# Copies into the stacked layout in smaller groups, with a third buffer for the split images

## The chip, the cores and the metric

One Trainium2 chip, eight NeuronCores. Each core runs the same program on its own 16 of 128 images; the cores exchange nothing. The metric is device time in microseconds of the slowest core. The engines are called TensorE (PE; PEld for its weight loads), VectorE (DVE), ScalarE (ACT), GpSimd (POOL) and SyncE (SP, which here only issues DMA transfers).

## The reference

```python
def _gn(v, G=32, eps=1e-5):                     # 128 channels, 32 groups of 4
    g = v.reshape(B_, G, C_ // G, H_, W_)
    m = jnp.mean(g, axis=(2, 3, 4), keepdims=True)
    s = jnp.var(g, axis=(2, 3, 4), keepdims=True)
    return ((g - m) / jnp.sqrt(s + eps)).reshape(v.shape)
...
yc = _dwconv(xc, cen_tensor)                    # 32 channels, 3x3
yh = _dwconv(xh, dir_tensor[:, None, :])        # 24 channels each, 5 taps on a line
yv = _dwconv(xv, dir_tensor[:, :, None])
yd1 = _dwconv(xd1, dir_tensor[:, :, None] * eye)
yd2 = _dwconv(xd2, dir_tensor[:, :, None] * eye[:, ::-1])
out_cen = mix(cen2cen, yc) + mix(par2cen, yh + yv) + mix(dia2cen, yd1 + yd2)
od_cen = mix(cen2dir, yc)
out_dirs = [od_cen + mix(dir2dir, t) for t in (yh, yv, yd1, yd2)]
...
x = x + _L0_conv_ref(_gn(x), ...)               # x: 128 x 128 x 48 x 48, float32
```

Each image of 128 channels and 48 x 48 pixels is normalised by groups of four channels, convolved channel by channel, mixed over the channels and added to itself.

## The kernel before

A core has 16 images, m = 0 to 15 (`B` = 16). An image lies with its channels on the 128 partitions and is worked on in five chunks of rows, four of 10 rows (480 pixels) and one of 8 (384), `NCH` = 5; chunk t = 5m + c counts through all images, `T` = 80. Loads and stores move an image in two halves: the long half, chunks 0 to 2 (720 KB), and the short half, chunks 3 and 4 (432 KB). `images` holds eight images (`XR`).

One chunk goes through these steps. VectorE measures it (L508) once its half is loaded; from five chunks follow scale and bias (`chain`, with small matmuls on TensorE, L742 and L750). ScalarE normalises it twice: to float32 (`xn_piece`, L420) and to float16, the high part in `split` (L426, counted by `hi_made`). GpSimd subtracts the two, which gives the low part in `split` (`low_part`, L371, counted by `lo_made`). `split` has `NR` = 2 image buffers. DMA copies then bring an image's `split` into `stacked`, a layout in which the partitions of a tile hold the high part twice (copies 0 and 1) and the low part once (copy 2), `COPIES` = 3, and four channels of a group lie side by side. `stacked` has `ER` = 3 image buffers. TensorE convolves a chunk by 36 matmuls of 32 columns (`conv`, L718), ScalarE and VectorE bring the result out of PSUM as high and low part (L442, L599), TensorE mixes three chunks later (`mix`, 12 matmuls, L731), VectorE adds the image (L606, counted by `added`), and SyncE stores each half.

Every engine's order is written out by hand. TensorE: `conv(t)`, then `mix(t-3)`; the first `conv` of an image waits for all its copies (`wait_stacked`). ScalarE at step t: `y_hi(t)`, then `normalise` up to chunk t + 11 (`normalised`; a table sets the first 14 steps). The first chunk of image m waits in `place_free` for the copies of image m - `NR`, since it overwrites their buffer.

A copy is issued by `stack_copy(eng, m, copy, part, done)`: it waits for the free `stacked` buffer (`y_made`), for all five high parts of image m (copies 0 and 1) or its low parts (copy 2), and starts the DMA. Each copy has three parts by channels: part 0 (16 groups, 300 KB) from SyncE's queue, parts 1 and 2 (8 groups each, 150 KB) from GpSimd's. Images 0 and 1 are stacked by another way, `stack_first`.

SyncE runs through steps t in this order: the copies of an image m whose `normalised_step(m)` was the step before (all three), the store of a half that falls on t, the load of a half that falls on t (`LOAD_AHEAD` = 22 steps ahead for the long half, two steps later for the short). A store at step t waits for `added` of t - 4; a load of image 8 on waits for the store that frees its place. GpSimd does the five low parts of an image and then `stack_rest(m)`, its six copies.

Of the kernel before, what the change touches and what calls it, by code (L numbers as in the profile page):

```python
# [47 lines left out]
NCH = len(ROWS)  # L48
# [16 lines left out]
COPIES = 3  # L65
# [2 lines left out]

XN = 3
XR = 8  # L70
NR, ER = 2, 3
YR, OR = 4, 3
YS = 6
Y_SCALE = 16.0
# [32 lines left out]
def build(nc, x_in, tables_in, out):  # L107
    B = x_in.shape[0]
    T = B * NCH
# [4 lines left out]
    with ctx:  # L114
# [6 lines left out]
        def sem(name):  # L121
            return ctx.enter_context(nc.semaphore(name))
# [61 lines left out]
        hi_made = sem("hi_made")  # L184
        lo_made = sem("lo_made")
        first_lo_made = sem("first_lo_made")
        stack_loaded = [sem(f"stack_loaded{s}") for s in range(ER)]
        first_stacked = [[sem(f"first_stacked{m}_{h}") for h in range(2)] for m in range(2)]
        rest_loaded = [sem(f"rest_loaded{s}") for s in range(ER)]
# [4 lines left out]
        added = sem("added")  # L194
# [4 lines left out]
        def xn(t):  # L199

            return pixels(images[:, XR - 1, :], t) if t < NCH else xn_piece[:, t % XN, 0:ROWS[t % NCH] * HW]
# [9 lines left out]
        def wait(eng, s, count):  # L211
            if count > 0:
                eng.wait_ge(s, count)

        def wait_low(eng, t):

            if t in VECTOR_LOW:
                eng.wait_ge(first_lo_made, VECTOR_LOW.index(t) + 1)
            else:
                eng.wait_ge(lo_made, t + 1 - len([v for v in VECTOR_LOW if v < t]))  # L220
# [11 lines left out]
        def normalised(t):  # L232

            return NORMALISED[t] if t < len(NORMALISED) else min(T, t + NORM_AHEAD)
# [9 lines left out]
        def normalised_step(m):  # L244

            return min(t for t in range(-1, T) if normalised(t + 1) >= NCH * (m + 1))
# [8 lines left out]
        def stack_copy(eng, m, copy, part, done):  # L255

            n, e = m % NR, m % ER
            eng.wait_ge(stack_zeroed[e], ZEROED[e])
            wait(eng, y_made, NCH * (m - ER + 1))
            if copy < 2:  # L260
                eng.wait_ge(hi_made, NCH * (m + 1))
            else:
                wait_low(eng, NCH * m + NCH - 1)
            a, b = PARTS[part]
            eng.dma_start(stacked[SLOTS * a + copy:SLOTS * (b - 1) + copy + 1:SLOTS, e, :, BASE:BASE + SPAN],  # L265
                          split[SLOTS * a:SLOTS * b, n, copy // 2, 0:SPAN]).then_inc(done, 16)
# [4 lines left out]
        def _(sp):  # L271
            def half(ap, h):
                first, last = HALVES[h]
                return ap[:, ROW0[first] * HW:(ROW0[last] + ROWS[last]) * HW]

            def load(m, h):
                if m == XR - 1:
                    wait_low(sp, NCH - 1)
                    sp.wait_ge(first_lo_made, len(VECTOR_LOW))

                wait(sp, stored[m % XR][h], 16 * (m // XR))
                sp.dma_start(half(images[:, m % XR, :], h), half(x_d[m, :, :], h)).then_inc(loaded[m % XR][h], 16)

            def store(m, h):
                sp.wait_ge(added, NCH * m + HALVES[h][1] + 1)
                sp.dma_start(half(out_d[m, :, :], h), half(images[:, m % XR, :], h)).then_inc(stored[m % XR][h], 16)
# [33 lines left out]
                    stack_first(1, copy, h)  # L320
            for t in range(T + STORE_LAG):
                for m in range(2, B):
                    if t == normalised_step(m) + 1:
                        for copy in range(COPIES):
                            stack_copy(sp, m, copy, 0, stack_loaded[m % ER])
                for m in range(B - 1):
                    for h in range(2):
                        if t == NCH * m + HALVES[h][1] + STORE_LAG:
                            store(m, h)
                for m in range(LOADED, B):  # L330
                    for h in range(2):
                        if t == max(0, NCH * m - LOAD_AHEAD) + 2 * h:
                            load(m, h)

            for c in range(NCH):
# [10 lines left out]
        def _(pool):  # L346
# [14 lines left out]
            def low_part(t):  # L361
                m, c = divmod(t, NCH)


                pool.wait_ge(hi_made, t + 1)
                if t in POOL_XN:
                    pool.wait_ge(first_xn_made, POOL_XN.index(t) + 1)
                elif t in SCALAR_XN:
                    pool.wait_ge(second_xn_made, SCALAR_XN.index(t) + 1)
                at = ROW0[c] * PITCH  # L370
                nc.gpsimd.tensor_tensor(  # L371
                    rows(split[:, m % NR, 1, :], at, ROWS[c]),
                    xn(t).rearrange("p (r w) -> p r w", w=HW),
                    rows(split[:, m % NR, 0, :], at, ROWS[c]), ALU.subtract).then_inc(lo_made, 1)
# [5 lines left out]
                nc.gpsimd.tensor_tensor(conv_w16[:, j, :, :], diag, across(tap_part[:, j, :], WIDE),  # L380
                                        ALU.mult).then_inc(weights_made, 1)

            def stack_rest(m):
                for copy in range(COPIES):
                    for part in (1, 2):
                        stack_copy(pool, m, copy, part, rest_loaded[m % ER])

            for e in range(ER):
                pool.wait_ge(stack_zeroed[e], ZEROED[e])
# [7 lines left out]
            for m in (1, 2):  # L397
                for t in range(NCH * m, NCH * m + 2):
                    first_normalise(t)
                for t in range(NCH * m, NCH * (m + 1)):  # L400
                    low_part(t)
            stack_rest(2)
            for t in range(3 * NCH, T):
                low_part(t)
                if t % NCH == NCH - 1:
                    stack_rest(t // NCH)

        @block.scalar
        def _(act):
# [441 lines left out]
```

## Time and profile before

| | us |
|---|---|
| median of 3 runs | 242.04 (241.37 to 242.62) |
| the profiled execution, its own time | 241.9 |
| span of its slowest core (core 5) | 240.0 |
| spans of the eight cores | 232.5 to 240.0 |
| TensorE matmuls busy, core 5 | 206.3 |
| VectorE, ScalarE, GpSimd busy | 175.8, 160.6, 140.1 |
| time outside the span | 1.9 |

The profile shows the slowest core's one execution. A row of the chain of waits is a piece of the work that ended last, followed back to its releaser; "issue" in it is time in which the engine waited for nothing that the profile shows. A timeline row merges neighbouring instructions of one line; "[1.73 <-issue]" is the idle time before it and what ended it. Stretches give busy time by engine, with the mean busy share of the core's 16 DMA engines. TensorE's granted clock stands at 1.00 in all stretches used here.

### The profile page before, as it was taken

Reading aid. Unit: us, or ns where it says so; the run is one execution under the profiler, and the core shown is the slowest. Engines: PE = TensorE matmul, PEld = TensorE weight load, DVE = VectorE, ACT = ScalarE, POOL = GpSimd, SP = SyncE. Lnnn points to the kernel's source line nnn. Section 1 sums busy time; section 2 is a strip of 40 time slices with the busy share of each in tenths; the row PEclk is TensorE's granted clock in tenths of the full one; section 3 lists DMA queues with packets and bytes.
Section 4 is the critical chain, followed back from the end, with each engine's and each line's share of the span. In section 5 each row is a group of like instructions: output and inputs, shape, how many; then the busy total and the mean of one; then the engine's idle time right before and its main releaser. Section 6 shows DMA issues by size and latency. Waiting matters only on the chain.

```text
span 240.0 us, 9683 instructions; the slowest of 8 cores (232.5 to 240.0 us)
## 1 busy us (share of the span) xinstructions
PE 206.3 (86%) x4130; PEld 164.3 (68%) x4130; DVE 175.8 (73%) x407; ACT 160.6 (67%) x253; POOL 140.1 (58%) x177
## 2 busy tenths in 40 slices
PE   0198869859895999999799897969799999999993
PEld 0055556438593797778668594957669899978991
DVE  4589998874974888978859595876859794545454
ACT  8171977969484887878768685866958888832320
POOL 9465797787633667576655838375573949460000
PEclk9999999999999999999999999999999999999999
DMA  7998994999799599999998998989796857687135
GB/s 150 291 329 274 337 323 155 310 331 342 263 285 350 223 333 357 333 360 322 341 326 295 341 306 318 299 305 329 264 302 236 288 221 275 238 294 286 59 146 197
DMA packets 21930, 68.03 MB, mean 283 GB/s; under 512 B 6016, under 2 KB 7936, under 8 KB 21888
## 3 DMA queue, kind: packets, MB, share of 16 engines
q1 hardware_dynamic: 15168, 54.50, 66.7%
q0 software_dynamic: 6720, 12.91, 16.3%
q8 instruction: 33, 0.54, 0.9%
q14 instruction: 9, 0.07, 0.1%
HBM read 19.05 MB, written 18.87 MB: 158 GB/s over the span
## 4 chain that ended last, share of the span: by engine, by line
PE 74%; DVE 12%; issue 7%; DMA 3%; ACT 2%; SPq 1%; DVEq 0%; ACTq 0%
PE y_ps L718 55%; PE out_ps L731 18%; DVE piece_stats L508 4%; DMA images<-x 3%; DVE y_sb L599 1%; DVE split L591 1%; DVE images L606 1%; ACT split L426 1%; PE stat_ps L742 1%; DVE chan_stats L512 1%; ACT xn_piece L420 1%; SPq L304 1%; ACT y_sb L442 0%; DVE mix_w L643 0%; PE stat_ps L750 0%
## 5 line engine op out<-in xcount | busy, mean ns | idle before, releaser
L718 PE MATMUL y_ps<-stacked,conv_w 128*32 128x480 f16 (+1 forms) x2880 | 175.9, 361 | 11.0 <-issue 10.9
L718 PEld LDWEIGHTS y_ps<-stacked,conv_w 128*32 128x32 f16 x2880 | 122.3, 96 | 35.9 <-issue 15.0
L371 POOL TENSOR_TENSOR split<-xn_piece,split 128x480 f16<-128x480 f32 (+1 forms) x75 | 77.1, 1034 | 62.9 <-ACT split L426 60.9
L442 ACT ACTIVATE y_sb<-y_ps,y_scale 128x480 f16<-128x480 f32 (+1 forms) x80 | 51.5, 643 | 55.3 <-PE y_ps L718 55.3
L599 DVE SCALAR_TENSOR_TENSOR y_sb<-y_ps,y_scale,y_sb 128x480 f16<-128x480 f32 (+1 forms) x80 | 55.4, 692 | 41.7 <-ACT y_sb L442 40.9
L731 PE MATMUL out_ps<-y_sb,mix_w 128*32 128x480 f16 (+1 forms) x960 | 77.4, 358 | 3.4 <-issue 3.2
L426 ACT ACTIVATE split<-images,norm_bias,norm_scale 128x480 f16<-128x480 f32 (+1 forms) x80 | 60.1, 761 | 2.5 <-DVE norm_bias L550 2.5
L420 ACT ACTIVATE xn_piece<-images,norm_bias,norm_scale 128x480 f32<-128x480 f32 (+1 forms) x71 | 53.9, 760 | 2.2 <-DMA stacked<-split 2.2
L508 DVE BATCH_NORM_STATS2 piece_stats<-images 128x6 f32<-128x480 f32 (+1 forms) x80 | 49.3, 630 | 8.0 <-DMA images<-x 8.0
L731 PEld LDWEIGHTS out_ps<-y_sb,mix_w 128*32 128x32 f16 x960 | 46.7, 96 | 11.9 <-issue 4.1
L606 DVE SCALAR_TENSOR_TENSOR images<-out_ps,images 128x480 f32<-128x480 f32 (+1 forms) x80 | 49.9, 627 | 2.2 <-PE out_ps L731 2.2
L265 POOL DMA_DIRECT2D stacked<-split x84 | 45.7, 546 | 2.5 <-issue 0.4
L742 PE MATMUL stat_ps<-chan_stats,tables 128*32 128x1 f32 x128 | 5.6, 173 | 14.5 <-DVE chan_stats L512 14.5
L742 PEld LDWEIGHTS stat_ps<-chan_stats,tables 128*32 128x32 f32 x128 | 5.8, 111 | 16.9 <-issue 10.7
L447 ACT ACTIVATE std<-stat_ps,eps 128x1 f32<-128x1 f32 x16 | 4.0, 250 | 8.8 <-PE stat_ps L750 8.8
L758 PE MATMUL out_ps<-stacked 128*96 128x480 f16 x34 | 9.6, 455 | 0.0
L522 DVE SCALAR_TENSOR_TENSOR spread<-mean_gap,chan_stats 128x1 f32<-128x1 f32 x16 | 9.1, 566 | 0.1
L350 POOL MEMSET stacked<- 128x5212 uint32 (+1 forms) x2 | 7.7, 3898 | 0.3 <-POOLq L841 0.3
L758 PEld LDWEIGHTS out_ps<-stacked 128*96 128x96 f16 x34 | 5.1, 154 | 4.0 <-issue 2.4
L750 PEld LDWEIGHTS stat_ps<-spread,tables 128*32 128x32 f32 x128 | 5.5, 111 | 2.9 <-DVE spread L522 2.4
L750 PE MATMUL stat_ps<-spread,tables 128*32 128x1 f32 x128 | 5.8, 173 | 1.3 <-DVE spread L522 1.3
L528 DVE RECIPROCAL newton<-std 128x1 f32<-128x1 f32 x16 | 2.6, 163 | 5.2 <-ACT std L447 5.1
(40 smaller groups left out, 47.8 us busy)
## 6 DMA issues: line engine op xcount, KB each, us to landing
stacked<-split SPq DMA_DIRECT2D x42, 299.8 KB, 4.0
stacked<-split POOLq DMA_DIRECT2D x84, 149.9 KB, 4.8
images<-x SPq DMA_DIRECT2D x15, 720.0 KB, 9.5
out<-images SPq DMA_DIRECT2D x15, 720.0 KB, 7.6
images<-x SPq DMA_DIRECT2D x16, 432.0 KB, 8.4
out<-images SPq DMA_DIRECT2D x15, 432.0 KB, 7.2
stacked<-split SPq DMA_DIRECT2D x6, 375.0 KB, 4.7
stacked<-split SPq DMA_DIRECT2D x6, 224.5 KB, 3.9
```

Source lines behind the costliest of these rows:

```text
L265: eng.dma_start(stacked[SLOTS * a + copy:SLOTS * (b - 1) + copy + 1:SLOTS, e, :, BASE:BASE + SPAN], split[SLOTS * a:SLOTS * b, n, copy // ...
L371: nc.gpsimd.tensor_tensor(rows(split[:, m % NR, 1, :], at, ROWS[c]), xn(t).rearrange("p (r w) -> p r w", w=HW), rows(split[:, m % NR, 0, : ...
L420: return nc.scalar.activation(xn(t), pixels(images[:, m % XR, :], c), ACT.Identity, bias=norm_bias[:, m % 4:m % 4 + 1], scale=norm_scale[: ...
L426: nc.scalar.activation(rows(split[:, m % NR, 0, :], ROW0[c] * PITCH, ROWS[c]), px.rearrange("p (r w) -> p r w", w=HW), ACT.Identity, bias= ...
L442: nc.scalar.activation(y_sb[:, t % YS, 0, 0:n], y_ps[:, t % YR, 0:n], ACT.Identity, scale=y_scale[:, 0:1]).then_inc(y_hi_made, 1)
L508: nc.vector.bn_stats(piece_stats[:, m % 2, c, :], pixels(images[:, s, :], c)).then_inc(stats_made, 1)
L599: nc.vector.scalar_tensor_tensor(y_sb[:, t % YS, 1, 0:n], y_ps[:, t % YR, 0:n], y_scale[:, 0:1], y_sb[:, t % YS, 0, 0:n], ALU.mult, ALU.su ...
L606: nc.vector.scalar_tensor_tensor(px, out_ps[:, t % OR, 0:ROWS[c] * HW], 1.0 / Y_SCALE, px, ALU.mult, ALU.add).then_inc(added, 1)
L718: mm = nc.tensor.matmul(y_ps[WIDE * j:WIDE * (j + 1), t % YR, 0:ROWS[c] * HW], conv_w16[:, j, k, :], rows(stacked[:, m % ER, j, :], BASE + ...
L731: mm = nc.tensor.matmul(out_ps[own, t % OR, 0:n], mix_w16[:, w, own], y_sb[:, t % YS, y, 0:n], start=(k == 0), stop=(k == 2))
L742: mm = nc.tensor.matmul(stat_ps[own, 2 * (m % 2):2 * (m % 2) + 1], group_mean[:, own], chan_stats[:, m % 2, 0:1], start=True, stop=True)
L758: nc.tensor.matmul(out_ps[0:96, 0, 0:TILES * 120], stacked[:, ER - 1, 0, 0:96], stacked[:, ER - 1, :, 0:120], start=True, stop=True)
```

## The change

`NR` becomes 3, so `split` has a third image buffer and `place_free(m)` waits for the copies of image m - 3. SyncE issues one copy per step: copy 0 where all three were, copy 1 one step later and copy 2 two steps later, each behind a wait for `hi_made` that asks for one more chunk of the next image (5(m + 1) + copy). GpSimd issues its two parts of copy 0 ahead of the next image's first low part, those of copy 1 ahead of the second, those of copy 2 ahead of the third; image 15's six copies stay together at the end. Each load of image 5 on gets a wait for `added`, t - 5 for the long half and t - 6 for the short.

```diff
--- before.py
+++ after.py
@@ -68,7 +68,7 @@
 
 XN = 3
 XR = 8
-NR, ER = 2, 3
+NR, ER = 3, 3
 YR, OR = 4, 3
 YS = 6
 Y_SCALE = 16.0
@@ -320,9 +320,10 @@
                     stack_first(1, copy, h)
             for t in range(T + STORE_LAG):
                 for m in range(2, B):
-                    if t == normalised_step(m) + 1:
-                        for copy in range(COPIES):
-                            stack_copy(sp, m, copy, 0, stack_loaded[m % ER])
+                    copy = t - normalised_step(m) - 1
+                    if 0 <= copy < COPIES:
+                        sp.wait_ge(hi_made, min(T, NCH * (m + 1) + copy))
+                        stack_copy(sp, m, copy, 0, stack_loaded[m % ER])
                 for m in range(B - 1):
                     for h in range(2):
                         if t == NCH * m + HALVES[h][1] + STORE_LAG:
@@ -330,6 +331,7 @@
                 for m in range(LOADED, B):
                     for h in range(2):
                         if t == max(0, NCH * m - LOAD_AHEAD) + 2 * h:
+                            wait(sp, added, t - 5 - h)
                             load(m, h)
 
             for c in range(NCH):
@@ -380,10 +382,9 @@
                 nc.gpsimd.tensor_tensor(conv_w16[:, j, :, :], diag, across(tap_part[:, j, :], WIDE),
                                         ALU.mult).then_inc(weights_made, 1)
 
-            def stack_rest(m):
-                for copy in range(COPIES):
-                    for part in (1, 2):
-                        stack_copy(pool, m, copy, part, rest_loaded[m % ER])
+            def stack_rest(m, copy):
+                for part in (1, 2):
+                    stack_copy(pool, m, copy, part, rest_loaded[m % ER])
 
             for e in range(ER):
                 pool.wait_ge(stack_zeroed[e], ZEROED[e])
@@ -399,11 +400,12 @@
                     first_normalise(t)
                 for t in range(NCH * m, NCH * (m + 1)):
                     low_part(t)
-            stack_rest(2)
             for t in range(3 * NCH, T):
+                if t % NCH < COPIES:
+                    stack_rest(t // NCH - 1, t % NCH)
                 low_part(t)
-                if t % NCH == NCH - 1:
-                    stack_rest(t // NCH)
+            for copy in range(COPIES):
+                stack_rest(B - 1, copy)
 
         @block.scalar
         def _(act):
```

SyncE, around the copies of one image in the middle of the run; `stacked<-split` is one copy, `out<-images` a store (864 columns the short half, 1440 the long one), `images<-x` a load. Before:

```order
L286 DMA out<-images 128x1440 [waits added]
L282 DMA images<-x 128x1440 [waits stored3_0]
L265 DMA stacked<-split 16x4x2398 [waits hi_made,y_made,stack_zeroed2] x2
L265 DMA stacked<-split 16x4x2398 [waits lo_made,y_made,stack_zeroed2]
L286 DMA out<-images 128x864 [waits added]
L282 DMA images<-x 128x864 [waits stored3_1]
L286 DMA out<-images 128x1440 [waits added]
L282 DMA images<-x 128x1440 [waits stored4_0]
```

SyncE at the same place, now:

```order
L286 DMA out<-images 128x1440 [waits added]
L282 DMA images<-x 128x1440 [waits stored3_0,added]
L265 DMA stacked<-split 16x4x2398 [waits y_made,hi_made,stack_zeroed2]
L286 DMA out<-images 128x864 [waits added]
L265 DMA stacked<-split 16x4x2398 [waits y_made,hi_made,stack_zeroed2]
L282 DMA images<-x 128x864 [waits stored3_1,added]
L265 DMA stacked<-split 16x4x2398 [waits y_made,lo_made,stack_zeroed2,hi_made]
L286 DMA out<-images 128x1440 [waits added]
L282 DMA images<-x 128x1440 [waits stored4_0,added]
```

The second copy has moved behind the short half's store, the third behind its load and ahead of the long half's store.

GpSimd, the low parts of one image and the copies of the image before, in the middle of the run (`split` is the low part, 128x8x48 the last chunk of an image). Before:

```order
L371 TENSOR_TENSOR split<-xn_piece,split 128x8x48
L265 DMA stacked<-split 8x4x2398 x6
L371 TENSOR_TENSOR split<-xn_piece,split 128x10x48 x4
L371 TENSOR_TENSOR split<-xn_piece,split 128x8x48
L265 DMA stacked<-split 8x4x2398 x6
```

GpSimd, now:

```order
L373 TENSOR_TENSOR split<-xn_piece,split 128x8x48
L265 DMA stacked<-split 8x4x2398 x2
L373 TENSOR_TENSOR split<-xn_piece,split 128x10x48
L265 DMA stacked<-split 8x4x2398 x2
L373 TENSOR_TENSOR split<-xn_piece,split 128x10x48
L265 DMA stacked<-split 8x4x2398 x2
L373 TENSOR_TENSOR split<-xn_piece,split 128x10x48 x2
```

The six copies in one run have become three pairs, with one low part of the next image between them.

## Rows read from the trace of the kernel before

**Rows 1.** The page: TensorE (busy us, share, instructions) and the queue of instructions.

```profile
PE 206.3 (86%) x4130; PEld 164.3 (68%) x4130; DVE 175.8 (73%) x407; ACT 160.6 (67%) x253; POOL 140.1 (58%) x177
...
q8 instruction: 33, 0.54, 0.9%
```

**Rows 2.** The chain of waits: start us, us, what; five such gaps from 118.13 on.

```profile
49.86 2.56 issue
...
73.52 2.56 issue
...
118.13 1.76 issue
...
172.43 1.38 issue
```

**Rows 3.** Busy time by stretches: us, busy by engine (count), PEclk, DMA share, GB/s.

```profile
116.80:186.00 69.20, 61.39 (x1286) 48.94 (x1280) 52.29 (x121) 49.90 (x80) 41.89 (x56) 1.00 0.91 305
80.00:116.80 36.80, 36.51 (x776) 30.14 (x770) 31.01 (x73) 29.94 (x48) 24.95 (x33) 1.00 0.97 330
186.00:222.00 36.00, 36.00 (x751) 32.96 (x744) 22.95 (x43) 23.04 (x36) 20.65 (x29) 1.00 0.73 267
```

**Rows 4.** Busy time by stretches, from the end of one gap to the next; four intervals.

```profile
132.88:146.60 13.72, 11.99 (x251) 9.33 (x250) 10.73 (x25) 10.00 (x17) 8.67 (x12) 1.00 0.92 311
```

**Rows 5.** Busy time by short stretches, around two gaps.

```profile
78.00:80.00 2.00, 2.00 (x52) 1.73 (x48) 1.93 (x6) 1.86 (x3) 0.00 (x0) 1.00 0.42 164
...
143.00:144.00 1.00, 1.00 (x31) 1.00 (x26) 0.96 (x6) 1.00 (x2) 0.00 (x0) 1.00 1.00 369
...
145.00:146.00 1.00, 0.00 (x0) 0.00 (x0) 1.00 (x3) 1.00 (x2) 1.00 (x3) 1.00 0.71 274
```

**Rows 6.** Timeline of SyncE, one image: start us, us, engine, line, operation, count.

```profile
130.79 1.83 SPq L265 DMA_DIRECT2D stacked<-split  x3
132.68 1.50 SPq L286 DMA_DIRECT2D out<-images  x1
...
136.82 0.34 SPq L286 DMA_DIRECT2D out<-images  x1
137.20 1.02 SPq L282 DMA_DIRECT2D images<-x  x1
```

**Rows 7.** Timeline of ScalarE, the same image: high parts.

```profile
132.12 0.78 ACT L426 ACTIVATE split<-images,norm_bias,norm_scale 128x480 f16<-128x480 f32 x1
...
136.06 0.78 ACT L426 ACTIVATE split<-images,norm_bias,norm_scale 128x480 f16<-128x480 f32 x1
```

**Rows 8.** Timeline of GpSimd, the same image.

```profile
131.61 3.42 POOL L265 DMA_DIRECT2D stacked<-split  x6
...
136.91 1.06 POOL L371 TENSOR_TENSOR split<-xn_piece,split 128x480 f16<-128x480 f32 x1 [0.78 <-ACT split L426]
```

**Rows 9.** The page: transfers by issuer (count, KB each, median us to landing); extremes.

```profile
stacked<-split SPq DMA_DIRECT2D x42, 299.8 KB, 4.0
stacked<-split POOLq DMA_DIRECT2D x84, 149.9 KB, 4.8
images<-x SPq DMA_DIRECT2D x15, 720.0 KB, 9.5
...
images<-x SPq DMA_DIRECT2D x16, 432.0 KB, 8.4
...
DMA to landing us min/median/max: 2.4/4.3/9.7
```

**Rows 10.** Timeline of TensorE: first matmul of the same image.

```profile
144.43 0.37 PE L718 MATMUL y_ps<-stacked,conv_w 128*32 128x480 f16 x1
```

**Rows 11.** Timelines of ScalarE and VectorE, early.

```profile
52.49 0.79 ACT L420 ACTIVATE xn_piece<-images,norm_bias,norm_scale 128x480 f32<-128x480 f32 x1 [2.18 <-DMA stacked<-split]
...
66.46 0.78 ACT L426 ACTIVATE split<-images,norm_bias,norm_scale 128x480 f16<-128x480 f32 x1
...
75.66 0.66 DVE L508 BATCH_NORM_STATS2 piece_stats<-images 128x6 f32<-128x480 f32 x1 [3.36 <-DMA images<-x]
```

## The prediction

> **What bounds the kernel now.** I read the page's engine and queue lines first, then the chain of waits, then the timelines around one gap, and last the busy time by stretches. TensorE is busy for 206 of the 240 us [rows 1], so the question is what its gaps are. The chain shows them [rows 2]: pieces called "issue", in which TensorE waits for nothing the profile can name. One of 2.56 us stands at 49.86, one of 2.56 us at 73.52, and then five stand one per image, from 118.13 (1.76 us) to 172.43 (1.38 us), about 7.8 us for the five. In the stretch without image loads, 186 to 222 us, there is none: three images take 36.0 us, 12.0 each, and TensorE is busy throughout. The five images from 116.8 to 186 take 69.2 us, 13.8 each [rows 3].
>
> What is awaited? Between the end of one of these gaps and the end of the next TensorE runs 251 matmuls and 250 weight loads [rows 4], and so it is, within three instructions, in the other three such intervals. Queue 8, of kind "instruction", moved 33 packets and 0.54 MB, 16 KB each [rows 1], for 8,260 matmuls and weight loads: some 250 to a packet. So a gap comes with every second packet of TensorE's own program. And it ends when the DMA runs dry: the share is 1.00 in 143:144, 0.71 in 145:146, and TensorE resumes at 146.60 [rows 5]. I conclude, without a row that names it, that TensorE waits there for its next instructions, and that their packet stands behind the data transfers already queued.
>
> The rows of one image show why much is queued [rows 6]. At 130.79 SyncE issues its three copies in a row, then at 132.68 the store of the short half and after that its load; at 136.82 and 137.20 follow the store and the load of the long half. GpSimd issues six copies in one burst, 131.61 to 135.03 [rows 8]. With the sizes [rows 9] one image moves 3 x 0.30 + 6 x 0.15 + 2 x 0.72 + 2 x 0.43 = 4.1 MB. At the 330 GB/s of the busiest stretch [rows 3] that is 12.4 us, more than TensorE's 12.0: while loads run, the DMA is nearly a second bound.
>
> **The change part by part.** *SyncE's copies.* Copy 0 stays where it was. Copy 1 now waits for ScalarE's next high part, which ends at 132.12 + 0.78 = 132.9, copy 2 for the one after, at 136.06 + 0.78 = 136.84 [rows 7]. With 0.61 us per issue (1.83 / 3) copy 2 ends at 137.45. Queued behind copy 1 is the short half's load, which before stood behind the store alone; behind copy 2 the long half's store and load, which move from 136.82 and 137.20 to about 137.45 and 137.85. Those who wait for them: VectorE's statistics for the load, many microseconds later, and a load eight images on for the store. I take these delays of 0.6 us at nothing; if the cover were gone they would cost 0.6 per image.
>
> *GpSimd's copies.* The burst of 3.42 us becomes three pairs of 1.14 us. The last pair comes behind the low part that starts at 136.91 and takes 1.06 us [rows 8]: it is issued from 137.97 to 139.11, 4.1 us later than before. TensorE wants that image at 144.4 [rows 10]. The cover for landing shrinks from 9.4 to 5.3 us. GpSimd's copies take 4.8 us in the median, the extremes of all copies are 2.4 and 9.7 [rows 9]. I take the median, since a pair finds a shorter queue ahead of it than a sixth copy does: no wait. At the far end, 9.7, it is 4.4 us per image. The low parts behind the burst come up to 2 us earlier, which nobody waits for.
>
> *Loads held to the additions.* In the order of SyncE's work each of these loads stands behind a store that waits for the same or a later addition, in the kernel before already: a load at step t asks for t - 5 (long half) or t - 6 (short), a store at step t asks for t - 4, so the one a step ahead has asked for t - 5. The added waits hold nothing and cost nothing but their issue.
>
> *Third buffer.* ScalarE's high parts no longer wait for the copies two images back. The trace has one such wait, 2.18 us at 52.49 [rows 11]; TensorE's gap before it is for the copies themselves. Worth 0 here, but without it the late copies would stall ScalarE. It costs one more small memset on VectorE, under its wait for the first image.
>
> *The queue at the fetch.* This is the term that decides. I suppose, as an estimate, that a packet is asked for when TensorE enters the packet before it, half way between the gaps: 132.88 + 6 = 138.9 in rows 4. Before, all 4.1 MB of the image had been issued by then. Now the long half's load (0.72 MB) is issued from about 137.85 to 138.9 and GpSimd's last pair (0.30 MB) up to 139.1, so 0.5 to 1.0 MB stand behind the fetch instead of ahead of it: 1.5 to 3 us at 330 GB/s, against gaps of 1.4 to 1.8. For the gaps alone that is 7.8 us. But the DMA's work stays: its share from 116.8 to 186 is 0.91 [rows 3], and if it ran at the 0.97 of 80 to 116.8, the best it does here, the same work would take 69.2 x 0.91 / 0.97 = 64.9 us. That is 4.3 us gained, and I take that, not the 7.8. The bounds are 0 and 69.2 - 60.0 = 9.2, TensorE's own floor.
>
> *The start.* The gap at 49.86 waits for the copies of the first image that is stacked this way. Its last pair now comes behind two low parts, about 4 us later, but with less in the queue; between a loss and a gain of 1.3 us I take 0. The gap at 73.52 has two causes: VectorE waits until 75.66, 3.36 us, for an image load [rows 11], and TensorE for VectorE's statistics; a late packet may lie on top. ScalarE's next high part there ends only at 66.46 + 0.78 = 67.2 [rows 11], and copies 1 and 2 with the transfers behind them wait for it, so a queue that before was full (that load waited in it) is idle for some microseconds and then takes the same work later. The load meets a shorter queue (gain up to 2), but what was idle at 78 to 80 (share 0.42 [rows 5]) is then busy, and a later packet waits (loss up to 2). I take 0, between -2 and +2.
>
> The sum is made against the profiled execution, 241.9 us, which lies 0.1 under the median of the runs; the 1.9 us outside its span stay. 241.9 - 4.3 = **237.6**.
>
> **The rivals.** *Late pairs (slower).* If the last pair lands later than 5.3 us after its issue, TensorE waits at the start of every image. It decides from there. For it: landings of up to 9.7 exist, and the median of 4.8 leaves 0.5. Against: those long ones belong to bursts of six. At 7.25 us, half way from the median to the longest, each of eight images with loads loses 2 us, 16 us; but a waiting TensorE lets the queue drain, and the gaps of 4.3 go. Half of the 16 less 4.3 is +3.7: 245.6.
>
> *Nothing comes of it.* The DMA moves the same bytes, and a fetch that waits for the whole image's work waits for it in any order; or the gaps are no fetch at all and the queue's order does not touch them. For it: the gaps end only with an almost empty queue, and no row names the fetch. 241.9. The Trainium skill ("Runtime: NRT & Kernel Launch", Instruction fetch mechanics) says that each engine prefetches its next 16 KB block while it runs the present one and that the cost of the boundary is mostly hidden; "DMA: Bandwidth & Descriptors" (Queues, rings and completion order) adds that a DMA engine takes turns between its queues packet by packet. By these a fetch would not wait behind other queues' work, and the result would be this rival's. The trace disagrees as far as it goes: gaps at every second 16 KB, ending when the share drops to 0.71.
>
> *All gaps go.* If the fetch is always ahead of the load and the DMA's work fits beside it, the five gaps (7.8) and the one at 73.52 (2.56) vanish: 241.9 - 10.4 = 231.5. Against it speaks the DMA's 12.4 us per image.
>
> **How the numbers follow.** Forecast 237.6, chance 0.43; all gaps go, 231.5, 0.13; nothing, 241.9, 0.23; late pairs, 245.6, 0.21. A measurement of this kernel tells apart about 0.5%, 1.2 us. Faster by more than that: the first two and a little of the third, 0.57; within, 0.22; slower, 0.21. The range leaves out about one in ten on either side: down to 232.5, short of the case where all gaps go, and up to 244.0, in the midst of the late pairs. The unknown at the start (±2) lies inside.
>
> **What would show it.** Right: the five gaps shrink below 1 us, the share of the DMA from about 117 to the last load rises towards 0.97, images there take some 13 us. Wrong: gaps at an image's first matmul, ended by copies of GpSimd's (late pairs); gaps of 1.4 to 1.8 us at the same spacing of 501 instructions (nothing). It would also be wrong if VectorE waits for loads in the middle of the run, as it did at 75.66.

## The result, and the profile after

The changed kernel takes 256.45 us (median of 4 runs, 255.14 to 260.62), the kernel before 242.33 (4 runs beside it, 241.37 to 243.02): ratio 1.057, interval 1.050 to 1.063. Ratios, here and below, compare only executions in the faster of two states that all kernels here show, so they can differ a little from the quotient of the medians. The prediction was 237.6, between 232.5 and 244.0, so the change is slower where a gain was forecast. What came is the rival of the late pairs, larger than its 245.6.

The profiled execution took 255.14 us, the span of its slowest core (core 4) 253.3, that of the others 243.9 to 251.2. From its page (the engines, the group of TensorE's convolution with its idle time, GpSimd's copies), answering to [rows 1, 9]:

```profile
PE 211.9 (84%) x4130; PEld 168.2 (66%) x4130; DVE 177.4 (70%) x408; ACT 160.8 (64%) x253; POOL 139.8 (55%) x177
...
L720 PE MATMUL y_ps<-stacked,conv_w 128*32 128x480 f16 (+1 forms) x2880 | 174.5, 369 | 17.4 <-issue 15.1
...
stacked<-split POOLq DMA_DIRECT2D x84, 149.9 KB, 4.9
```

The median landing of GpSimd's copies is 4.9 us, as good as the 4.8 before. Nothing in this view points at them.

The chain of waits does (start us, us, what), answering to [rows 2]:

```profile
51.10 4.40 issue
71.47 7.06 DMA images<-x
97.28 1.07 issue
110.57 2.51 issue
126.94 1.87 issue
141.03 2.54 issue
...
163.21 8.83 DMA stacked<-split
185.98 1.31 issue
```

In one place the chain names the cause itself: a copy into `stacked`, 8.83 us from the start of its issue to its landing. The "issue" pieces are the same wait where no releaser was found, as the timelines around one image show (start us, us, engine, line, operation, count, idle time before it), answering to [rows 6, 8, 10]:

```profile
133.01 0.54 SPq L265 DMA_DIRECT2D stacked<-split  x1
133.60 0.58 SPq L286 DMA_DIRECT2D out<-images  x1
134.29 0.73 SPq L282 DMA_DIRECT2D images<-x  x1
...
134.08 1.11 POOL L265 DMA_DIRECT2D stacked<-split  x2
...
143.57 2.06 PE L720 MATMUL y_ps<-stacked,conv_w 128*32 128x480 f16 x36 [2.54 <-issue]
```

GpSimd's last pair, the two parts of copy 2, is issued at 134.08, between SyncE's store and load of the long half at 133.60 and 134.29. How long the pair takes from issue to landing stands in the view of GpSimd's copy line (L265), for that pair and for one late in the run where no loads are left:

```profile
L265 POOL DMA_DIRECT2D stacked<-split x2: 537/556/575, 134.1 to 134.6; - x2
...
DMA to landing us min/median/max: 7.2/8.0/8.8
...
L265 POOL DMA_DIRECT2D stacked<-split x2: 537/556/575, 216.8 to 217.3; - x2
...
DMA to landing us min/median/max: 4.3/4.7/5.2
```

The second copy of the pair starts at 134.6 and lands 8.8 us later, at 143.4; TensorE starts at 143.57. It ran out of work at 141.03, 6.4 us after that copy's issue. In the other loaded images it is the same: the last pairs' second copies land at 113.0, 128.7, 157.1, 172.0 and 187.2, and TensorE's first matmuls follow at 113.08, 128.82, 157.18, 172.13 and 187.30. Late in the run the pair takes 5.2 and nobody waits.

Busy time by stretches (columns as in [rows 3]):

```profile
78.00:80.00 2.00, 0.43 (x16) 0.32 (x20) 1.45 (x3) 0.48 (x2) 1.07 (x1) 1.00 1.04 415
80.00:82.00 2.00, 2.00 (x32) 1.04 (x24) 1.75 (x8) 0.70 (x2) 0.00 (x0) 0.56 1.06 407
82.00:84.00 2.00, 2.00 (x36) 1.26 (x32) 1.86 (x4) 1.30 (x3) 0.62 (x1) 0.59 0.99 280
98.30:199.40 101.10, 89.05 (x1792) 71.88 (x1792) 71.83 (x167) 68.70 (x111) 57.10 (x76) 0.97 0.85 284
200.00:224.00 24.00, 24.00 (x508) 22.05 (x503) 15.92 (x32) 19.38 (x31) 16.53 (x23) 1.00 0.71 255
```

The seven images 5 to 11 run from 98.3 to 199.4. In the kernel before the same seven are this stretch:

```profile
92.00:186.20 94.20, 86.10 (x1801) 68.54 (x1795) 73.32 (x169) 69.91 (x113) 58.72 (x78) 1.00 0.93 314
```

Nearly all of the 13.3 us between the spans (253.3 less 240.0) arises by the end of these stretches: 3.1 by the first matmul of image 2 (51.10 + 4.40 = 55.50, before 49.86 + 2.56 = 52.42 [rows 2]), 3.2 more by image 5 (98.3 against 92.0), and 6.9 in the seven images (101.1 against 94.2). Of the 6.9, TensorE's idle time is 12.05 - 8.10 = 3.95; the rest, 89.05 - 86.10 = 2.95, is matmuls that take longer, with a granted clock of 0.97 where it was 1.00. The rows of 80 to 84 show that best: after a stretch in which TensorE was busy for 0.43 of 2.00 us the clock stood at 0.56 and 0.59, so at its lower level of 1.2 GHz for most of the time, and 4 us gave the work of 2.3. That is about half of the 3.2.

The fetch gaps themselves are all but gone. The seven waits that make up the 15.1 us of "issue" in L720 all stand at an image's first matmul: 4.40, 1.07, 2.51, 1.87, 2.54 and 1.31 in the chain, and 1.39 at 157.18. The five gaps of [rows 2] came shortly after an image's first matmul (the one that ends at 146.60 [rows 4] after that at 144.43 [rows 10]); on this core one gap of 0.77 us, ahead of a mix at 170.15, is all that answers to them now.

### The profile page after: what moved, and what is told of

Read it like the earlier page. It is cut to its first block, busy times and chain, and to the rows that moved or that the text cites. A ratio compares the mean times of both kernels' runs of the same rounds, so it can differ in the third digit from the quotient of the medians.

```text
span 253.3 us, 9738 instructions; the slowest of 8 cores (243.9 to 253.3 us)
## 1 busy us (share of the span) xinstructions
PE 211.9 (84%) x4130; PEld 168.2 (66%) x4130; DVE 177.4 (70%) x408; ACT 160.8 (64%) x253; POOL 139.8 (55%) x177
## 3 DMA queue, kind: packets, MB, share of 16 engines
q0 software_dynamic: 6720, 12.91, 14.2%
## 4 chain that ended last, share of the span: by engine, by line
PE 63%; DVE 13%; DMA 9%; issue 8%; ACT 3%; POOL 1%; SPq 1%; DVEq 0%; ACTq 0%; POOLq 0%
PE y_ps L720 47%; PE out_ps L733 15%; DMA images<-x 6%; DVE piece_stats L510 5%; DMA stacked<-split 3%; DVE y_sb L601 1%; ACT split L428 1%; DVE split L593 1%; DVE spread L524 1%; ACT xn_piece L422 1%; DVE images L608 1%; POOL stacked L265 1%; DVE chan_stats L514 1%; PE stat_ps L752 1%; POOL split L373 1%
## 5 line engine op out<-in xcount | busy, mean ns | idle before, releaser
L720 PE MATMUL y_ps<-stacked,conv_w 128*32 128x480 f16 (+1 forms) x2880 | 174.5, 369 | 17.4 <-issue 15.1
L720 PEld LDWEIGHTS y_ps<-stacked,conv_w 128*32 128x32 f16 x2880 | 120.2, 98 | 44.7 <-issue 24.7
L601 DVE SCALAR_TENSOR_TENSOR y_sb<-y_ps,y_scale,y_sb 128x480 f16<-128x480 f32 (+1 forms) x80 | 55.4, 692 | 56.3 <-ACT y_sb L444 55.7
L733 PE MATMUL out_ps<-y_sb,mix_w 128*32 128x480 f16 (+1 forms) x960 | 75.0, 368 | 0.9 <-issue 0.8
L733 PEld LDWEIGHTS out_ps<-y_sb,mix_w 128*32 128x32 f16 x960 | 46.0, 99 | 9.6 <-issue 3.3
L265 POOL DMA_DIRECT2D stacked<-split x84 | 46.7, 558 | 0.2
L744 PE MATMUL stat_ps<-chan_stats,tables 128*32 128x1 f32 x128 | 4.8, 173 | 15.0 <-DVE chan_stats L514 15.0
L524 DVE SCALAR_TENSOR_TENSOR spread<-mean_gap,chan_stats 128x1 f32<-128x1 f32 x16 | 10.1, 631 | 0.1
L760 PE MATMUL out_ps<-stacked 128*96 128x480 f16 x34 | 8.6, 419 | 0.0
L752 PE MATMUL stat_ps<-spread,tables 128*32 128x1 f32 x128 | 4.9, 173 | 4.3 <-DVE spread L524 4.3
```

Source lines behind the costliest of these rows:

```text
L601: nc.vector.scalar_tensor_tensor(y_sb[:, t % YS, 1, 0:n], y_ps[:, t % YR, 0:n], y_scale[:, 0:1], y_sb[:, t % YS, 0, 0:n], ALU.mult, ALU.su ...
L720: mm = nc.tensor.matmul(y_ps[WIDE * j:WIDE * (j + 1), t % YR, 0:ROWS[c] * HW], conv_w16[:, j, k, :], rows(stacked[:, m % ER, j, :], BASE + ...
L733: mm = nc.tensor.matmul(out_ps[own, t % OR, 0:n], mix_w16[:, w, own], y_sb[:, t % YS, y, 0:n], start=(k == 0), stop=(k == 2))
L752: mm = nc.tensor.matmul(stat_ps[own, 2 * (m % 2) + 1:2 * (m % 2) + 2], group_mean[:, own], spread[:, :], start=True, stop=True)
L760: nc.tensor.matmul(out_ps[0:96, 0, 0:TILES * 120], stacked[:, ER - 1, 0, 0:96], stacked[:, ER - 1, :, 0:120], start=True, stop=True)
```

## The experiments

The reading to be tested has two parts. Spreading SyncE's copies moves the long half's load behind TensorE's program packets and does away with most of the fetch gaps; spreading GpSimd's copies puts the last pair beside that same load, and it lands too late.

**GpSimd's copies in a burst again (e1)**, the rest of the change kept.

```diff
-                if t % NCH < COPIES:
-                    stack_rest(t // NCH - 1, t % NCH)
+                if t % NCH == 0:
+                    for copy in range(COPIES):
+                        stack_rest(t // NCH - 1, copy)
```

> The changed kernel with GpSimd's six copies of an image in one burst again, right after the image's last low part; SyncE's copies one per chunk, the third buffer and the holds stay. Theory A (GpSimd's last pair, issued two chunks late behind the long half's store and load, is what TensorE waits for): the gaps of 1.7 to 3.2 us at the first matmul of images 5 to 12 go, the time falls from 256 to 238 to 243. Theory B (SyncE's own copy 2, two chunks late, is as much to blame): gaps of over 1 us at the first matmul stay at most images and the time stays above 249.

234.25 us (4 runs), ratio to the kernel before 0.970 (0.963 to 0.978). What TensorE's convolutions wait for (line, releaser: us, times, longest):

```profile
PE y_ps L721 <- DMA stacked<-split: 1.2, 2, 0.7
PE y_ps L721 <- issue: 0.4, 1, 0.4
```

And its loaded stretch by busy time, from image 6 to image 12:

```profile
103.84:178.22 74.38, 72.65 (x1543) 58.29 (x1537) 62.59 (x145) 59.88 (x96) 50.00 (x66) 1.00 0.92 334
```

The 17.4 us that this line waited in the change have become 1.8 by the page (1.6 of them in the two rows above), and an image takes 12.4 us (74.38 / 6). Two gaps of 0.62 and 1.11 us are left ahead of mixes; the other seven cores have no "issue" piece over 0.4 us in their chains between 80 and 190 us, where each of the eight has 2.1 to 7.8 us of them in the kernel before. GpSimd's spread alone makes the change slow, by some 21 us (1.057 less 0.970, of 242); what remains of it is faster than the kernel before, by more than was expected here.

**SyncE's copies in a row again (e2)**, GpSimd's in pairs.

```diff
-                    copy = t - normalised_step(m) - 1
-                    if 0 <= copy < COPIES:
-                        sp.wait_ge(hi_made, min(T, NCH * (m + 1) + copy))
-                        stack_copy(sp, m, copy, 0, stack_loaded[m % ER])
+                    if t == normalised_step(m) + 1:
+                        for copy in range(COPIES):
+                            stack_copy(sp, m, copy, 0, stack_loaded[m % ER])
```

> The changed kernel with SyncE's three copies in a row again, as before; GpSimd's copies in pairs, the third buffer and the holds stay. Theory A: the late pair is still there and still behind the long half's store and load, so the gaps at the first matmul stay, 250 to 256. Theory B: SyncE's copies land early again, the time falls to 245 or less.

253.18 us, ratio 1.043 (1.029 to 1.056). A last pair of its middle, in the view of the copy line:

```profile
L265 POOL DMA_DIRECT2D stacked<-split x2: 540/558/575, 131.2 to 131.8; - x2
...
DMA to landing us min/median/max: 8.8/9.3/9.7
```

The pair is as late as in the change, so SyncE's order has no part in that. Whether the 1.4% between this run and the change is a small price of SyncE's order stays open, since the two intervals overlap.

**The third buffer alone (e3)**: the kernel before with `NR` = 3.

```diff
-NR, ER = 2, 3
+NR, ER = 3, 3
```

> The kernel before with the third image buffer of split alone. Both theories: within 1.5 us of the kernel before, 240.5 to 243.5; ScalarE's wait of 2.18 us near 52 goes, TensorE's wait for the copies there stays. If the buffer itself did harm (ScalarE running ahead), it would be above 245.

242.88 us (10 runs), ratio 1.006 (0.998 to 1.013): no difference beyond the noise. ScalarE's wait of 2.18 us is gone, as expected.

**The burst with two buffers (e9)**: e1 with `NR` = 2.

> The changed kernel with GpSimd's six copies in one burst again (as in the run that took 234.25 us), and with two image buffers for the split instead of three. If the third buffer is worth nothing once GpSimd's copies are back in a burst: within 0.5% of 234.3. If SyncE's copies 1 and 2, now issued one and two steps later, hold up ScalarE's first high part two images on: ScalarE shows waits for the copies at an image's first chunk, up to 2 us, and the time is 235 to 240, more where VectorE and TensorE then wait for ScalarE.

234.93 us, ratio 0.970 (0.954 to 0.985), as in e1. ScalarE has no wait for a copy; what is new in its list of waits is 0.4 us for GpSimd's low part, once. On its slowest core TensorE has four gaps left, 1.19, 1.94, 0.41 and 1.02 us, all at borders of its program's packets. The third buffer shows no worth with the burst either.

**The loads not held (e4)**: the change without its added wait.

```diff
                         if t == max(0, NCH * m - LOAD_AHEAD) + 2 * h:
-                            wait(sp, added, t - 5 - h)
                             load(m, h)
```

> The changed kernel without the wait for the additions ahead of the loads. Both theories: the waits hold nothing, since a store ahead of each load in SyncE's order asks for as much; within 2 us of the changed kernel, 254 to 258.5. If the holds delay the loads, the time falls by more than 2 us and VectorE's waits for loads shrink.

255.06 us, ratio 1.058 (1.049 to 1.066), like the change. The holds have no effect that shows.

**The long half one addition later (e5)**: GpSimd's pairs stay, but SyncE's store of the long half, and with it the load queued behind it, waits for one chunk more.

```diff
-                sp.wait_ge(added, NCH * m + HALVES[h][1] + 1)
+                sp.wait_ge(added, NCH * m + HALVES[h][1] + 2 - h)
```

> The changed kernel with one edit: the store of the long half waits for one more addition, so that store and the long half's load behind it (1.44 MB) are issued some 2.5 us later, after GpSimd's last pair and not just ahead of it. Theory A (the pair lands 8 to 9 us after its issue because these transfers stand in front of it or beside it): it lands within 5.5 us, the gaps at the first matmul of images 5 to 12 fall below 0.7 us, the time is 235 to 243. Theory C (the pair is late by its own issue, two chunks late, whatever else is queued): the gaps of 1.7 to 3.2 us stay, 250 or more.

240.51 us, ratio 0.989 (0.981 to 0.998). SyncE's timeline around one image, the store and the load of the long half:

```profile
130.03 0.35 SPq L286 DMA_DIRECT2D out<-images  x1
130.49 0.89 SPq L282 DMA_DIRECT2D images<-x  x1
```

The last pair of the same image, by its copy line:

```profile
L265 POOL DMA_DIRECT2D stacked<-split x2: 537/556/575, 128.7 to 129.2; - x2
...
DMA to landing us min/median/max: 3.3/4.2/5.1
```

The pair is issued 1.3 us ahead of the store instead of half a microsecond behind it, and takes 5.1 us instead of 8.8. About 16 of the 21 us come back (1.057 less 0.989) though GpSimd's order is untouched. What makes the pair late is what lies beside it. Not all of the expectation came: at image 5 a gap of 1.26 us is left, and a part of the 16 us may be what the same edit gives without a late pair (e6).

The DMA queues show how. For the change, the packets of three stretches after the issue at 134.08 (q0, software, is GpSimd's: 12.91 MB in all, its 84 copies of 150 KB are 12.6; q1 is SyncE's; columns packets, MB, share of 16 engines). First 135.2 to 136.8, where q0 has no line, then the total of 137.2 to 138.8, then all of 136.8 to 143.4:

```profile
q1 hardware_dynamic: 116, 0.61, 100.6%
...
DMA packets 57, 0.14 MB, mean 89 GB/s; under 512 B 31, under 2 KB 31, under 8 KB 57
...
q1 hardware_dynamic: 363, 1.52, 72.5%
q0 software_dynamic: 162, 0.31, 12.7%
```

And for e5, 130.2 to 132.4, from 1.5 us after its pair's issue on:

```profile
q1 hardware_dynamic: 96, 0.43, 48.0%
q0 software_dynamic: 166, 0.34, 44.3%
```

In e5 GpSimd's queue moves 0.34 MB, a pair's worth, in 2.2 us with near half of the engines' time. In the change 0.31 MB need 6.6 us, with 13% of it, while 1.52 MB of SyncE's pass. Within these 6.6 us lies a stretch of 1.6 us, 137.2 to 138.8, in which both queues together move only 89 GB/s; no run says why.

**The long half's store cut down (e7)**: the change, with 48 of the 1440 columns stored; the rest of the long half's output stays unwritten.

```diff
+                if h == 0:
+                    to, of = to[:, 0:HW], of[:, 0:HW]
+                sp.dma_start(to, of).then_inc(stored[m % XR][h], 16)
```

> The changed kernel, with the store of the long half cut down to 48 of its 1440 columns (25 KB instead of 720 KB), so that most of the long half's output of images 0 to 14 is left unwritten. GpSimd's last pair stays where it is, but only the load (720 KB) lies beside it and no longer the store. Theory A (the pair is late because it shares the DMA with the long half's 1.44 MB, in proportion to the bytes): the pair lands some 2 us earlier, about 7 us after its issue instead of 9; the gaps at the images' first matmuls halve or better, to about 1 us and less; time 240 to 247. Theory B (the pair is late because it is issued late, whatever lies beside it): gaps stay at 2 to 3 us, time 252 to 256.

243.25 us (10 runs), ratio 1.007 (1.001 to 1.012). One of its pairs:

```profile
L265 POOL DMA_DIRECT2D stacked<-split x2: 540/558/577, 126.2 to 126.8; - x2
...
DMA to landing us min/median/max: 6.3/7.2/8.1
```

This one is still late, with 8.1 us for its second copy; the one at 140.4 takes 6.8. Taking 695 KB out of the pairs' company gives back some 12 us (1.057 less 1.007), though the load stays there. The gaps in the chain did not all fall below 1 us: 1.84 and 1.86 are left at the first matmuls of images 5 and 8, and 1.15 at a border of the program's packets, after 2602 matmuls as in e1. The time came out as the bytes beside the pair have it and not as the hour of its issue would. This kernel also moves 10.4 MB less in all (15 stores of 695 KB), so by itself it does not separate the pair's neighbours from the total; e5, which moves every byte, does.

**The late long half in the kernel before (e6)**: the edit of e5 alone, without anything of the change.

> The kernel before with the same edit alone: store and load of the long half 2.5 us later, nothing of the change. If TensorE's gaps of 1.4 to 1.8 us (one per image from 118 on) are waits for its program behind the long half's transfers, the request now comes ahead of 1.44 MB: the gaps fall below 0.7 us, 234 to 239. If they follow from the DMA's total work or from nothing in the queue, the time stays within 1.5 us of the kernel before.

237.19 us, ratio 0.978 (0.969 to 0.987). On its slowest core (236.7 us, the other seven 229.7 to 232.7) these gaps are left in the chain:

```profile
127.26 1.82 issue
135.75 0.84 issue
142.49 2.66 issue
```

The first of them is no fetch gap. It stands at image 8's first matmul, at 129.09, and GpSimd's sixth copy of that image, which now has the long half's store and load of 121.69 and 122.08 beside it, lands at 129.0:

```profile
L265 POOL DMA_DIRECT2D stacked<-split x1: 537/537/537, 118.3 to 118.3; - x1
...
DMA to landing us min/median/max: 10.7/10.7/10.7
```

The other two are fetch gaps, and not below the 0.7 that was expected. Counted as in e1, the pieces sum to 0 to 2.2 us on the seven other cores and 5.3 on this one, 1.8 of it the late copy, against 2.1 to 7.8 in the kernel before. One store and load, moved by one chunk, take away a good part of the fetch gaps. No copy was touched.

**TensorE's program shifted (e8)**: the kernel before with extra waits at the head of TensorE's program that are met at once, some 128 instructions, half a packet.

```diff
+            for _ in range(256):
+                pe.wait_ge(gaps_zeroed, 1)
```

> The kernel before with 128 instructions that only wait for what has long been there, at the start of TensorE's program, while it waits for the first image. If the gaps come at the borders of 16 KB packets of the program, they keep their spacing of some 501 matmuls and weight loads, but come 128 instructions (1.3 chunks, about 3.2 us) earlier in the image, so no longer 1 us behind the image's first matmul; the request then falls ahead of the long half's store and load, and the gaps shrink below 1 us. If the gaps belong to a place in the image, they stay at 1 us behind the first matmul and at 1.4 to 1.8 us.

245.94 us in one run; the waits themselves hold up the start by 4.51 us at 10.67 in its chain. The gaps there:

```profile
10.67 4.51 issue
...
107.69 3.02 issue
...
147.80 1.27 issue
167.09 0.53 issue
173.59 1.62 issue
```

Busy time by stretches, from the end of one of these gaps to the end of another:

```profile
110.73:149.07 38.34, 37.07 (x753) 31.69 (x753) 29.37 (x68) 28.08 (x45) 23.37 (x31) 0.96 0.90 316
149.07:175.21 26.14, 23.99 (x501) 20.50 (x502) 20.96 (x48) 19.96 (x32) 16.64 (x22) 1.00 0.95 331
149.07:167.60 18.53, 18.02 (x375) 16.48 (x376) 14.92 (x34) 15.20 (x25) 12.24 (x18) 1.00 0.93 333
```

753 + 753 matmuls and weight loads are six packets of 251, 501 + 502 four, 375 + 376 three, where [rows 4] had two. The gaps keep the grid of 250 instructions, and the grid has moved. Counted from the start, TensorE has run 1850, 2100, 2351, 2602 and 2852 matmuls at the five gaps of the kernel before; the gaps left in e1, e9 and e6, the late copy apart, stand on the same grid of 125 (2602 and 2852; 1599, 1850, 1975 and 2100; 2226 and 2351). Here the counts are 1536, 2289, 2664 and 2790, some 63 matmuls and as many loads off that grid: half a packet, as far as such counts show it, since they cannot see a shift by whole packets. And in TensorE's timeline the gap that ends at 110.71 now falls into an image's last chunk, whose matmuls read 384 columns:

```profile
110.71 1.64 PE L718 MATMUL y_ps<-stacked,conv_w 128*32 128x384 f16 x24 [3.01 <-issue]
```

Before, the gaps came after an image's first matmul; with 128 instructions more at the head this one comes ahead of it. A view of the DMA queues names what is awaited. In the kernel before, 144.20 to 144.30, in the middle of data packets:

```profile
q8 instruction: 1, 0.02, 61.2%
```

This packet of the program starts to move 2.4 us ahead of 146.60, where TensorE resumes. The packets of the other four gaps of [rows 2] start at 117.3, 130.4, 158.1 and 171.3, and TensorE resumes 2.4 to 2.6 us later; in this run it is 2.4 to 2.5 us for three of the four gaps (108.2, 146.6, 165.2) and 3.4 for the last (171.8), whose packet by its share takes 1.9 us where the others take 1.0. So the gaps are waits for the program, and e6 shows that the order of the data transfers has a part in whether they appear. Why a packet comes late is less clear: no row shows when it is asked for, and that the gaps would shrink here, with the request ahead of the long half, was expected and did not happen: this one is 3.0 us long.

**Burst and late long half together (e10)**: e1 with the edit of e5.

> GpSimd's copies in a burst, SyncE's one per chunk, third buffer, and the long half's store and load one addition later. If what is left of TensorE's gaps there (1.0 to 1.7 us at two images) is again the program behind the long half's transfers: 229 to 233, below the 234 without the delay. If the delayed loads reach VectorE late instead, 236 or more, with VectorE waiting for loads in the middle of the run.

232.52 us (4 runs, 232.08 to 232.71), ratio 0.961 (0.955 to 0.967): the lowest ratio of all and faster than both kernels, though its interval overlaps that of e1. Its loaded stretch by busy time, from image 6 to 12:

```profile
103.50:176.70 73.20, 72.86 (x1548) 58.01 (x1540) 63.48 (x147) 60.70 (x98) 50.95 (x68) 1.00 0.96 343
```

All that TensorE's convolutions wait for:

```profile
PE y_ps L721 <- DMA stacked<-split: 1.6, 2, 1.3
```

12.2 us per image, against TensorE's 12.0 [rows 3]; no gap without a name is left there.

**The long half two additions later (e11)**: as e10, with `+ 3 - 2 * h`.

> The changed kernel with GpSimd's six copies in one burst and the long half's store, with the load behind it, held for two more additions (the run with one more addition took 232.5 us). If one addition of delay already brings the load behind TensorE's program packet: no further gain, 231.5 to 233.5. If some packets still stand behind the long half: 229 to 231.5. If the load now comes too late for the store and load of the next half, which queue behind it on SyncE, the short half's load is late: 234 and more, with waits of VectorE for images.

234.07 to 260.31 us in four runs, too scattered for a ratio; none reached e10. A gain from waiting longer is not shown, and a loss is not either.

## Why the prediction was wrong

*What bounds the kernel* was right in the main: the five gaps (1.07 to 1.87 us, where "1.4 to 1.8" was read) are waits for program packets, and the order of the transfers has a part in them (e6, e8). The gap at 73.52 ends at such a packet as well, 2.6 us after its start at 73.5, as the prediction had allowed. But a gap does not end "when the DMA runs dry": the packet awaited at 146.60 starts at 144.2, in the busy time, before the share falls to 0.71. And 7.8 us is the slowest core's sum; the other cores have 2.1 to 6.4. The Trainium skill ("Runtime: NRT & Kernel Launch", Instruction fetch mechanics) calls the cost of such a boundary mostly hidden; the measured gaps disagree while images are loaded, and agree in e10, whose slowest core has none in the loaded stretch.

*SyncE's copies, the holds, the third buffer* were each costed at 0. For the holds and the buffer no run shows anything else (e4, e3 and e9). For SyncE's copies the intervals of e2 and the change overlap, so at most a small price; what their spread gains through the queue is in the term on the fetch.

*GpSimd's copies* is the step that failed: "I take the median, since a pair finds a shorter queue ahead of it than a sixth copy does: no wait." The queue ahead was not what counts. The cover was sized about right: 5.3 us were forecast from the end of the issue, and 5.8 are left (135.19 to 141.03). The landing was not. The pair moved from the burst at 131.61, two chunks ahead of the long half's 1.44 MB, to the moment at which these are issued, and shares the engines with them. It lands 8.8 us after its issue; the "far end, 9.7" was the nearer row. The median could not show this: it is taken over 84 copies, of which only the last pair of each loaded image is late, and it did not move (4.8, then 4.9). The rows for the right answer stood in [rows 6, 8]: SyncE's store and load at 136.82 and 137.20, and the pair's new place, worked out as 137.97. The term on the fetch even sets the two side by side, the load from 137.85 to 138.9 and the pair up to 139.1, but uses them only for the program's packet.

*The late pairs*, as a rival, had the wait and its deciding point, though it put the long landings down to bursts of six. Its price was cut by half because "a waiting TensorE lets the queue drain". It did not here: the long half's store waits for `added`, which follows TensorE, and the pair follows ScalarE's high parts, which follow TensorE too, so both slip together and meet again in each image. Nor did the price hold the slower matmuls (2.95 us in the seven images).

*The queue at the fetch* had the right sign and little more than half the size: -4.3 was forecast, and e1, which has it without the late pair, takes 3.0% less than the kernel before, 7.2 us of 241.9 (5.3 to 9.0). With the long half one addition later as well (e10) it is 9.4, near the 10.4 of "all gaps go". The sign does not prove the timing that was supposed for the request (see e8). The sizing took the DMA's share as its work and allowed a rise from 0.91 to 0.97. In e10 the share is 0.96, but it moves 343 GB/s where the kernel before moved 305 [rows 3]: 12% more bytes for 5% more share. A share of busy time is no fixed amount of work: in the change, 137.2 to 138.8, a share of 0.80 went with 89 GB/s.

*The start* was put at 0 and costs 3.1 us by image 2 and 6.3 by image 5. The last pair of image 2 is late there as well (4.40 us of gap for 2.56; its second copy is issued at 47.5 and lands at 55.4); with the burst back the chain of e1 has no gap over 0.7 us there. The other 1.2 us are lost ahead of that gap, 0.4 of them with the first load; the rest was not traced. The lateness passes on to the load that VectorE awaits: behind SyncE's copy, which waits for ScalarE's next high part, it is issued at 71.47 and lands at 78.53, where VectorE had its data at 75.66 before [rows 11] and at 73.2 in e1. TensorE idles for it, and the low clock follows.

## What to carry to other kernels

Before a transfer is moved, list what the other queues issue in the same microseconds and how many bytes that is; a landing time belongs to a place in the schedule and not to a kind of transfer, so read it at the nearest place with the same neighbours instead of from a median. A transfer with little cover goes ahead of the large transfers that nobody awaits, and if it cannot move, these can: holding one store and load for one more chunk was worth 2.2% by itself and 16 us beside the late pair. Gaps that come at a fixed count of instructions point to the program's own transfers; the packets of the queue of instructions, looked up ahead of each gap, can confirm it. Here they shrank, too, when large data was moved out of their way.

## What the hardware showed beyond expectation

A packet of TensorE's program is not of use at once: at the five gaps of the kernel before, it resumed 2.4 to 2.6 us after the packet had started to move, though by its share the packet itself took some 1.0.

The first packets of GpSimd's pair came late even before they had to share: from 135.2 to 136.8, 1.1 to 2.7 us after its issue began, its queue moved none, while SyncE's filled the engines (100.6%). Whether its descriptors were not there yet or were kept waiting, the runs don't separate.

By the Trainium skill ("DMA: Bandwidth & Descriptors", Anatomy of one DMA) a transfer on GpSimd's path takes 2.0 us plus its bytes at 436 GB/s, an estimate of 2.3 us for one copy of 150 KB. The trace has more for every last pair looked at: 3.3 and 5.1 us for its two copies in e5, 4.3 and 5.2 without loads, 7.2 and 8.8 in the change.

A gap of TensorE can cost more than its length: the idle time before 80 us was followed by 4 us at a granted clock of 0.56 and 0.59 in the change.
